# Graph network kernel: eight row buffers in two groups for the first gathers, and the small table columns stored in 16 pieces by SyncE

### What is the reference?

```python
def _graph_conv(x, src, dst, out_norm_src, in_norm_dst, W, b):
    xn = x * out_norm_src[:, None]
    msg = xn[src]
    agg = jax.ops.segment_sum(msg, dst, num_segments=N_NODES)
    agg = agg * in_norm_dst[:, None]
    return agg @ W + b
out_deg = jax.ops.segment_sum(ones, edge_src, num_segments=N_NODES)
in_deg = jax.ops.segment_sum(ones, edge_dst, num_segments=N_NODES)
h = relu(_graph_conv(x, ..., W1, b1))
h = relu(_graph_conv(h, ..., W2, b2))
x = _layernorm(x + h)
# three attention layers on the same graph: q[dst]*(k[src]+e), softmax per dst, sum of a*(v[src]+e), skip
x = _layernorm(x + three_transformer_convs(x, edge_attr_32, edge_index))
```

### What does the change do?

The first gathers write to eight row buffers instead of two. The buffers are ones that the first stage does not use otherwise (`gs`, `xin`, `x1b`, `hrow`). They form two groups of four chunks; a group has one semaphore for its gathers and one for its stores, and SyncE waits once a group. The `ext` copies of four chunks are issued together ahead of that wait. The `aux` columns are stored on SyncE's queue in 16 pieces, four of them after each of the groups 7 to 10 (chunks 28 to 43), behind the row stores of that group. ScalarE's two large stores are gone. The wait for the odd groups' row stores moves to the second round.

```diff
+AUX_FROM, AUX_PARTS, GROUP = 7, 16, 4
...
+        first_rows = [gt[0], gt[1], flat(xin[0]), flat(xin[1]), x1b[0][:, 0:HC], x1b[1][:, 0:HC], flat(hrow[0]), flat(hrow[1])]
...
-            def xd_body(i):
-                for b in range(2):
-                    c = 2 * i + b
-                    part = bass.ds(c * (NPAD // CH), NPAD // CH)
+            aux_rows = ext.rearrange("(p c) f -> p c f", p=P)
+            for g in range(CH // GROUP):
+                chunks_of = range(g * GROUP, (g + 1) * GROUP)
+                for c in chunks_of:
+                    part = slice(c * (NPAD // CH), (c + 1) * (NPAD // CH))
                     sp.dma_start(ext[part, 0:D], x[part, :]).then_inc(S["ext_stored"], 16)
-                    need(sp, ld["got"][b], 16 * T * (i + 1))
-                    sp.dma_start(rows(xd_rows)[:, bass.ds(c * HC, HC)], x1b[b][:, 0:HC]).then_inc(ld["st_xd"][b], 16)
-
-            pairs(sp, PAIRS, xd_body)
+                sp.wait_ge(ld["got"][g % 2], 16 * T * GROUP * (g // 2 + 1))
+                for c in chunks_of:
+                    sp.dma_start(rows(xd_rows)[:, c * HC:(c + 1) * HC], first_rows[c % (2 * GROUP)]).then_inc(ld["st_xd"][g % 2], 16)
+                if g == AUX_FROM:
+                    sp.wait_ge(S["aux_done"], 1)
+                for k in range((g - AUX_FROM) * GROUP, (g - AUX_FROM + 1) * GROUP):
+                    if 0 <= k < AUX_PARTS:
+                        cols = slice(k * NN // AUX_PARTS, (k + 1) * NN // AUX_PARTS)
+                        sp.dma_start(aux_rows[:, cols, D:XW], aux[:, cols, :]).then_inc(S["ext_stored"], 16)
...
-            for b in range(2):
-                sp.wait_ge(ld["st_xd"][b], LB)
+            sp.wait_ge(ld["st_xd"][0], LB)
...
                 if r:
                     opened(r)
+                    sp.wait_ge(ld["st_xd"][1], LB)
...
             pool.wait_ge(S["edges_loaded"], 64)
             for c in range(CH):
-                need(pool, ld["st_xd"][c % 2], 16 * (c // 2))
-                gathers(0, c, stage_i[1], x, NPAD - 1, lambda b, t: x1b[b][:, t * D:(t + 1) * D], D)
-
-            pool.wait_ge(S["ext_stored"], 16 * (CH + 2))
+                g = c // GROUP
+                if c % GROUP == 0:
+                    need(pool, ld["st_xd"][g % 2], 16 * GROUP * (g // 2))
+                gathers(ld["got"][g % 2], c, stage_i[1], x, lambda t: first_rows[c % (2 * GROUP)][:, t * D:(t + 1) * D], D)
+
+            pool.wait_ge(ld["st_xd"][0], LB)
+            pool.wait_ge(S["ext_stored"], 16 * (CH + AUX_PARTS))
...
-            act.wait_ge(S["aux_done"], 1)
-            for k in range(2):
-                cols = slice(k * EC, (k + 1) * EC)
-                act.dma_start(ext.rearrange("(p c) f -> p c f", p=P)[:, cols, D:XW], aux[:, cols, :]).then_inc(S["ext_stored"], 16)
```

More of the change, by code:

```diff
@@ L240, in gnn_kernel @@
         gs = [sb(f"gs{b}", [P, T, XW]) for b in range(2)]
+        flat = lambda t: t[:, :, :].rearrange("p t f -> p (t f)")
         gt = [g[:, :, :].rearrange("p t f -> p (t f)")[:, 0:HC] for g in gs]
@@ L326, in quads @@
             pairs(eng, QUADS, body)
-        flat = lambda t: t[:, :, :].rearrange("p t f -> p (t f)")
         def fj(t):
@@ L587, in _, with gathers @@
             pool.memset(eps_t[:, :], EPS).then_inc(S["pool_consts"], 1)
-            def gathers(phase, c, idx, table, bound, to, width):
+            def gathers(done, c, idx, table, to, width):
                 for t in range(T):
-                    pool.indirect_dma_start(out=to(c % 2, t)[:, 0:width], out_offset=None, in_=table,
+                    pool.indirect_dma_start(out=to(t)[:, 0:width], out_offset=None, in_=table,
                                             in_offset=bass.IndirectOffsetOnAxis(ap=idx[:, c * T + t:c * T + t + 1], axis=0),
-                                            ).then_inc(ld["got" if phase == 0 else "gat"][c % 2], 16)
+                                            ).then_inc(done, 16)
             def opened(r):
@@ L646, in _ @@
                 idx = stage_i[0] if r == 0 else gi[GI[r]]
-                table, bound, width = (ext, NPAD - 1, XW) if r == 0 else (tab_h1, EPAD + P - 1, D)
+                table, width = (ext, XW) if r == 0 else (tab_h1, D)
                 if r == 0:
@@ L651, in _ @@
                     need(pool, S["gc_msg"], r * CH + c - 1)
-                    gathers(1 + r, c, idx, table, bound, lambda b, t: gs[b][:, t, :], width)
+                    gathers(ld["gat"][c % 2], c, idx, table, lambda t: gs[c % 2][:, t, :], width)
                 fix(r)
@@ L674, in _ @@
                     need(pool, S["t_trg"], l * CH + c - 1)
-                    gathers(1 + r, c, idx, tab[l], NPAD + EPAD - 1, lambda b, t: gt[b][:, t * D:(t + 1) * D], D)
+                    gathers(ld["gat"][c % 2], c, idx, tab[l], lambda t: gt[c % 2][:, t * D:(t + 1) * D], D)
                     if l == 2 and c >= 2:
```

### What does the profiler show before the change?

The page is one execution under the profiler, slowest core; times in us unless marked ns, Lnnn a source line. Parts: engine busy times, 40 slices in busy tenths (PEclk is TensorE's granted clock), DMA queues, the critical chain, the costliest instruction groups (busy, mean ns, idle before and its releaser), DMA issues.

```text
span 4155.2 us, 68614 instructions
## 1 busy us (share of the span) xinstructions
PE 2575.4 (62%) x14011; PEld 2130.8 (51%) x14011; DVE 3029.5 (73%) x7354; ACT 2192.8 (53%) x7136; POOL 2964.9 (71%) x2791
## 2 busy tenths in 40 slices
PE   7994003888867888867677747777644444444442
PEld 2331002777756777756666646767634443434342
DVE  8999023999979999968888778888855555555554
ACT  6883002777758888854444424444434444444443
POOL 8886467777757667637777747777657777777775
PEclk9997555999988888867666656666655555555555
DMA  4448995666656666634444424444422223232221
GB/s 82 79 79 68 73 92 125 211 206 211 199 162 200 196 200 196 199 125 137 129 128 139 129 87 137 138 130 134 120 82 77 84 75 86 75 86 75 80 81 41
DMA packets 528060, 514.52 MB, mean 124 GB/s; under 512 B 276930, under 2 KB 419057, under 8 KB 527986
## 3 DMA queue, kind: packets, MB, share of 16 engines
q1 hardware_dynamic: 338738, 422.65, 33.3%
q0 software_dynamic: 88720, 89.48, 11.6%
q10 hardware_dynamic: 100528, 1.64, 4.2%
HBM read 218.37 MB, written 324.76 MB: 131 GB/s over the span
## 4 chain that ended last, share of the span: by engine, by line
POOL 36%; issue 20%; DVE 10%; PE 3%; DMA 1%; ACT 1%; DVEq 0%; POOLq 0%; SPq 0%; ACTq 0%
POOL gs L592 28%; POOL out L669 9%; DVE ps L1152 1%; DVE degrees_or_dense L1156 1%; PE ps L776 1%; PE ps L768 1%; DVE aux_or_rows L1549 1%; DVE aggF L1543 1%; DVE aux_or_rows L1177 1%; DVE ps L1173 1%; DVE degrees_or_dense L1475 1%; DVE nodes_or_dense L1468 1%; PE ps L760 0%; DMA gs<-tab,gi 0%; PE ps L773 0%
## 5 line engine op out<-in xcount | busy, mean ns | idle before, releaser
L592 POOL DMA_INDIRECT gs<-tab,gi x1176 | 1274.1, 1083 | 387.5 <-issue 372.6
L768 PE MATMUL ps<-ident,gs 128*128 128x128 f32 (+1 forms) x672 | 164.0, 392 | 847.2 <-DMA gs<-tab,gi 847.1
L592 POOL DMA_INDIRECT x1b<-in_x,stage_i x392 | 456.9, 1166 | 199.4 <-issue 129.3
L776 PEld LDWEIGHTS ps<-wpair,degrees_or_dense 128*128 128x128 f32 (+1 forms) x3584 | 552.8, 206 | 65.9 <-issue 9.6
L776 PE MATMUL ps<-wpair,degrees_or_dense 128*128 128x128 f32 (+1 forms) x3584 | 578.6, 296 | 0.0
L768 PEld LDWEIGHTS ps<-ident,gs 128*128 128x128 f32 (+1 forms) x672 | 103.1, 188 | 896.6 <-issue 895.2
L903 ACT ACTIVATE degrees_or_dense<-degrees_or_dense 128x64 f32<-128x64 f32 x1568 | 377.0, 244 | 300.1 <-DVE degrees_or_dense L1798 193.7
L592 POOL DMA_INDIRECT gs<-tab_h,gi x392 | 411.2, 1049 | 172.0 <-issue 113.4
L669 POOL DMA_INDIRECT out<-aux_or_rows,gi x392 | 412.8, 1053 | 132.1 <-issue 118.5
L760 PE MATMUL ps<-wkv,kvin 97*128 97x128 f32 x2352 | 495.3, 396 | 0.9 <-ACT kvin L1089 0.8
L760 PE MATMUL ps<-wqs,hdT 65*128 65x128 f32 x2352 | 484.1, 389 | 12.6 <-ACT hdT L1094 12.4
(11 more groups left out here) (291 smaller groups left out, 5909.8 us busy)
## 6 DMA issues: line engine op xcount, KB each, us to landing
tab<-nodes_or_dense SPq DMA_DIRECT2D x336, 224.0 KB, 2.3
agg_blk<-aggF SPq DMA_DIRECT2D x280, 256.0 KB
hd_blk<-hd SPq DMA_DIRECT2D x168, 256.0 KB
tab<-aux_or_rows SPq DMA_DIRECT2D x168, 224.0 KB
hrow<-tab SPq DMA_DIRECT2D x168, 224.0 KB
ext<-in_x SPq DMA_DIRECT2D x56, 448.0 KB
xin<-in_x SPq DMA_DIRECT2D x112, 224.0 KB
out<-ehots_or_sums_and_output SPq DMA_DIRECT2D x112, 224.0 KB
```

The lines of the kernel that those rows point to most:

```text
L592: pool.indirect_dma_start(out=to(c % 2, t)[:, 0:width], out_offset=None, in_=table, in_offset=bass.IndirectOffsetOnAxis(ap=idx[:, c * T + ...
L768: m = pe.transpose(to[0:w * D, t // 2 * P:(t // 2 + 1) * P], tiles(t, w), ident[:, :])
L776: m = pe.matmul(to[:, t * D:t * D + w], lhs[0:w, t // 2 * P:(t // 2 + 1) * P], wpair[k][0:w, 0:w], start=False, stop=t + 2 >= T, skip_grou ...
```

### How fast was the old version?

| | |
|---|---|
| median of 3 runs | 4161.87 us (4158.72 to 4166.26) |
| the profiled execution's own time | 4157.34 us |
| its span | 4155.2 us |
| POOL (GpSimd) busy | 2964.9 us (71%) |
| DVE (VectorE) busy | 3029.5 us (73%) |
| PE (TensorE) busy | 2575.4 us (62%) |
| ACT (ScalarE) busy | 2192.8 us (53%) |
| DMA queue q1 (issued by SyncE) | 338738 packets, 33.3% of 16 engines' span |
| DMA queue q0 (GpSimd's indirect DMAs) | 88720 packets, 11.6% |
| DMA queue q10 (issued by ScalarE) | 100528 packets, 4.2% |
| chain that ended last | POOL 36%, issue 20%, DVE 10% |

### Did it help?

New time over old: 0.9886, so faster.

The changed kernel takes 4113.59 us (median of 4 runs, 4109.91 to 4118.15); the kernel before, beside it, took 4160.3 us. The ratio is 0.9886 with a 95% interval of 0.9869 to 0.9903: 47 us faster, between 40 and 54. The profiled executions' spans are 4155.2 us before and 4116.4 us after.

What follows compares the result with a forecast made beforehand. The prediction took GpSimd's queue to bound the kernel where the change acts. With the first round starting 60 us earlier, 4161.87 - 60 gives 4102 us, range 4080 to 4138 us.

Steps and rivals of the forecast that it cites:

- GpSimd's queue bounds the kernel here, and what the first stage saves moves the end.: First round's gathers follow the first stage's last gather at 671.37 us; GpSimd time saved there should move the end equally.
- Without the buffer waits the stage would end 75 us earlier.: First stage, 350 to 665 us: without 69.4 us of row-store waits, gathers cost 0.94 + 0.30 us; end about 75 us earlier.
- the ceiling: The most the change could gain in the first stage: ending about 75 us earlier, without GpSimd's waits for row stores.
- Eight buffers hide most of these waits.: First stage: the eight row buffers hide most, not all, of GpSimd's 69.4 us of waits for row stores.
- The aux packets stay, and the queue of SyncE decides when the last buffers come free, at 24.2 ns a packet on 16 engines.: From 378 us, aux packets and row stores share SyncE's queue: 131072 / 16 x 24.2 ns = 198 us.
- That queue is done at 576 us, so the first round starts at 611 us.: Group 11's row stores end about 576 us; the last group's 28 gathers take 35 us; first round 60 us earlier.
- ScalarE and VectorE finish their preparation earlier, which nothing waits for.: Preparation on ScalarE and VectorE also ends earlier, but nothing waits for it; no gain was counted.
- The strongest way to the other side, a queue stretched to 275 us.: Aux packets at 31 ns and slowed ext packets stretch SyncE's queue to some 275 us; last group near 655, kernel about 4180 us.

### Why was the prediction right, and why the gain was 47 us and not 60?

The main cause: before the change GpSimd had two row buffers. While 100352 aux packets kept the DMA engines full for 186 us, it stood 69.4 us waiting for row stores. The DMA engines then ran at a share of 0.58 for 107 us while GpSimd caught up. With eight buffers it goes on gathering beside the aux stores, the waits fall to 34 us, and the first round starts 41.5 us earlier (671.4 to 629.9 us). The forecast had it 60 us earlier. The whole kernel went from 4160.3 to 4113.6 us.

- *GpSimd's queue bounds the kernel here, and what the first stage saves moves the end.* Right, as far as single executions can show it. The handover, the start of the first round's gathers, came 41.5 us earlier and the profiled span fell by 38.8 us. From the handover to the end, seven profiled executions took 3481 to 3499 us, so a gain of 15 us can be lost in one of them: with the eight buffers and the aux store left on ScalarE, the handover came 15.4 us earlier and the profiled span was 0.1 us shorter, while the median of its seven runs gained 0.5%.
- *Without the buffer waits the stage would end 75 us earlier.* The two terms given for it do not add up to 75: the waits alone are 69.4 us, and the 184 gathers from 350 to 665 us, at 0.94 + 0.30 us each, would end 87 us earlier. It was not reached by any kernel. Two had next to none of these waits. The one with the ext copies moved ahead (0.8 us of waits) started the first round 63.6 us earlier, with one stop of GpSimd of 10.7 us. The one with eight buffers and the aux store on ScalarE (no such wait) had its last gather of the stage done at 616 us, 55 us earlier, with two stops of 12.5 and 10.5 us. What the ceiling left out is that such stops stay.
- *Eight buffers hide most of these waits.* About half: 34.0 of 69.4 us were left.
- *The aux packets stay, and the queue of SyncE decides when the last buffers come free, at 24.2 ns a packet on 16 engines.* Right, and the rate was 24.3 ns. The Trainium skill, "DMA: Bandwidth & Descriptors", section "Queues, rings and completion order", says that the sync and scalar queues each have one ring on each of the same 16 DMA engines. The trace agrees so far as a mixed packet took the same time in these two kernels whether ScalarE's queue (24.2 ns) or SyncE's (24.3 ns) carried the aux packets. In other kernels with the engines as full it took 25.0 to 26.8 ns, so the rate is good to a tenth and no better.
- *That queue is done at 576 us, so the first round starts at 611 us.* This is the term that was mis-sized: the last buffers came free at 595 us, and the first round started at 630 us. SyncE issued the first piece at 385 us, and not at 378 us when aux was ready, because it stood behind its wait of 32.3 us for the gathers of chunks 28 to 31. And 138356 packets were moved in the stretch, not 131072: the sum had left out GpSimd's own 4448 gather packets and some ext packets behind the last row store. That is 7 us and 7284 / 16 x 24.3 ns = 11 us of the 19 missing. The rest of the step held: 35 us after the buffers came free, the first round started.
- *ScalarE and VectorE finish their preparation earlier, which nothing waits for.* Right for this kernel, but it hid half of what the change does. With the eight buffers and the aux store left on ScalarE, the ratio to the kernel before was only 0.9951, against 0.9886. ScalarE's queue was then blocked until 629.9 us, and GpSimd waited 40.3 us for VectorE's preparation. With the aux store on SyncE and two buffers, there was no gain (1.0010, 0.9999 to 1.0021). So neither half brings the whole. With four buffers in place of eight and aux on SyncE, the ratio was 0.9959 and 56.5 us of the waits were left.
- *The strongest way to the other side, a queue stretched to 275 us.* It did not happen: the stretch took 210 us.

What sets the end of the stage now is the packets that the DMA engines have to move after 385 us. In the changed kernel they free the last buffers at 595 us, and the engines have only GpSimd's gathers left to move from 624 us on, 6 us ahead of the first round. Two more runs bear on it. With the aux pieces spread over six groups, the waits of 34 us vanished and a gap of 32.9 us at the end took their place, with the time unchanged within the intervals (0.9895). With the 24 last ext copies (43008 packets) moved ahead of 385 us, where the engines were less than half busy (a share of 0.37 to 0.44 from 50 to 350 us in the kernel before), the waits fell to 0.8 us, the first round started at 607.8 us and the ratio was 0.9779. That ratio is from another session, in which the kernel before took 4191.56 us; the changed kernel (0.9886) was not run in it. By the ratios this order gains 45 us over the changed kernel, by the starts of the first round 22 us, and no run settles which.

The medians differ by 47 us and the profiled spans by 38.8 us. The 8 us between are scatter of single executions: the profiled one of the kernel before took 4157.34 us, 3.0 us under its median, and that of the changed kernel 4118.15 us, the slowest of its four and 4.6 us above its median.

### What carries over to other kernels?

When a producer stands still for buffers while another transfer fills the DMA engines, count the packets that must still move and where else they could go: more buffers bring the gain only until the queue itself ends the stage, and transfers that depend on nothing belong in front, where the engines are idle. Before moving a wait away, look for the waits hidden under it; here ScalarE's long issue would have taken more than half of the gain back (0.9951 against 0.9886). Estimate a queue's end with all packets on its engines, of other queues too, and from the time at which its issuer really gets to issue.

### What did the runs show that was not expected?

GpSimd's stream of gathers stops at fixed places, in the first stage 112 gathers apart. With the DMA engines less loaded the stop is 1.5 to 2.1 us. Amid the 16-byte packets the same places cost 5.8 to 12.5 us. One such stop in the kernel before, then the same place after the change, the next place with the ext copies ahead, and two with the buffers alone:

```profile
393.85 0.94 POOL L592 DMA_INDIRECT x1b<-in_x,stage_i  x1 [11.26 <-issue]
```
```profile
384.95 0.94 POOL L599 DMA_INDIRECT gs<-in_x,stage_i  x1 [2.04 <-issue]
```
```profile
539.03 0.95 POOL L599 DMA_INDIRECT gs<-in_x,stage_i  x1 [10.69 <-issue]
```
```profile
395.84 0.94 POOL L593 DMA_INDIRECT gs<-in_x,stage_i  x1 [12.47 <-issue]
547.28 0.94 POOL L593 DMA_INDIRECT gs<-in_x,stage_i  x1 [10.52 <-issue]
```

After the change the stop near 385 us was 9 us shorter. It ended at 384.95 us, just ahead of the first aux piece; before, it began when the aux store was already running. Whether any of the 41.5 us at the handover comes from this is not shown: GpSimd waited 34 us for row stores later in the same stretch, which a longer stop might only have shortened. The fixed places look like the loading of instructions. The Trainium skill, "Runtime: NRT & Kernel Launch", section "Instruction fetch mechanics", says that an engine's instructions are refilled in blocks of 256 and that crossing a block's end is "mostly hidden". Here the gap was 1.5 us at best and up to 12.5 us beside full DMA engines. That these gaps are such refills is inferred from their spacing; no run shows it.

The time of a packet is not one figure. In the kernel with the spread pieces, 9194 packets, mostly of 16 bytes, took 10 us (17.4 ns each on 16 engines), and 4953 packets of ext copies alone took 10 us as well (32.3 ns). Size alone does not set it. In the kernel with the ext copies ahead, 6370 packets, again mostly of 16 bytes, took 10 us (25.1 ns); 301 of them were GpSimd's gathers, where there were 166 among the 9194. That the gathers make the difference is a guess; no run was made on it. With the pieces spread, the end of the queue was forecast at 612 us at 24.3 ns a packet, and it came near 635 us. The 153239 packets from 385 to 635 us took 26.1 ns each; at 24.3 ns they would have been through at 618 us, so 17 us of the miss are the dearer packet and 6 us are packets that the forecast did not count.
